# Rotary embedding applied in token rows, score products in four row groups, and row maxima in halves, in a fused attention and mixture-of-experts kernel

## The diff under test

Normed queries and keys lie side by side in one row tile (XK, 320 columns). VectorE multiplies it by two tables in token rows (turn, transposed once at the start through TensorE); GpSimd adds the two products with the halves of the second one swapped. The sum is transposed by two transposes and one key product per 64 output rows, and ScalarE copies the bank. Key norms come from sums of squares per chunk of tiles. Raw scores use 32 rows per product in four banks. Row maxima come in two halves through one bank. GpSimd writes the bf16 key blocks. The order of the stages changes, and the pipeline has one more step.

```diff
-        XH = keep(at, "XH", [P, 2, 2, D], f32)
-        KH = keep(at, "KH", [P, 2, 2, P], f32)
-        rp = keep(at, "rp", [P, 2, 3 * P], f32)
-        QKT = keep(at, "QKT", [P, 2, 3, P], f32)
-        KBD = keep(at, "KBD", [P, 2, 2, G * S], f32)
+        QK = D + KV
+        XK = keep(at, "XK", [P, 2, QK], f32)
+        turn = keep(at, "turn", [P, 2, QK], f32)
+        rp = keep(at, "rp", [P, 2, QK], f32)
+        QKR = keep(at, "QKR", [P, 2, QK], f32)
...
-        plain_ps, swap_ps, max_ps, sc_ps, pv_ps, mix_ps = B[0], B[1], (B[2], B[3]), (B[4], B[5]), B[6], B[7]
+        qk_ps, max_ps, sc_ps, pv_ps, mix_ps = B[0], B[1], (B[2], B[3], B[4], B[5]), B[6], B[7]
...
-        FIRST, LOOP0, LOOP1, LAST = -2, 8, 30, TILES + 7
+        FIRST, LOOP0, LOOP1, LAST = -2, 10, 30, TILES + 8
         DRAIN = TILES + 1
         X_CHUNKS = [(0, 1), (1, 4), (4, 8), (8, 16), (16, TILES)]
+        RK_AT = (-2, -1, 2, 6, 9)
...
+                if isinstance(t, int) and t in RK_AT:
+                    c = RK_AT.index(t)
+                    lo, hi = X_CHUNKS[c]
+                    pool.wait_ge(ssq_done, c + 1)
+                    pool.tensor_tensor(rk[:, lo:hi, 0], ssq[:, lo:hi], neghalf[:, lo:hi], ALU.pow).then_inc(rk_done, 1)
...
+                    pool.wait_ge(kbd_done, u + 1)
+                    after(pool, maxb_scored, u - 1)
+                    pool.tensor_tensor(KA[0:S, q, :, :].rearrange("p b (g k) -> p b g k", g=2),
+                                       KBD[0:S, q, :, :].unsqueeze(2).to_broadcast([S, 2, 2, 2 * S]),
+                                       pmask[0:S, :].unsqueeze(1).unsqueeze(3).to_broadcast([S, 2, 2, 2 * S]), ALU.mult).then_inc(ka_done, 1)
+
...
-                    pool.tensor_tensor(QKT[:, q, :, :].rearrange("p a b -> p (a b)"), rp[:, 0, :], rp[:, 1, :], ALU.add).then_inc(qkt_done, 1)
+                    after(pool, qk_transposed, u - 1)
+                    for h in range(2):
+                        pool.tensor_tensor(halves(QKR[:, q, :])[:, :, h, :], halves(rp[:, 0, :])[:, :, h, :],
+                                           halves(rp[:, 1, :])[:, :, 1 - h, :], ALU.add).then_inc(summed, 1)
...
-                    act.activation(KA[0:S, q, :, :], KBD[0:S, q, :, :], ACT.Copy).then_inc(ka_done, 1)
...
+                    act.activation(QT[:, q, :, :].rearrange("p a b -> p (a b)"), qk_ps[:, 0:3 * P], ACT.Copy).then_inc(q_copied, 1)
...
+                if active(t, 2):
+                    u, q = t - 2, p
+                    act.wait_ge(scored, u + 1)
+                    after(act, pv_done, u - 1)
+                    act.activation(PT[:, q, :, :, :, :].rearrange("p n a b c -> p (n a) (b c)"),
+                                   PS[:, 2:6, 0:2 * P], ACT.Exp).then_inc(probs_done, 1)
...
+                if isinstance(t, int) and t == -1:
+                    pe.wait_ge(tables, 7)
+                    for v in range(2):
+                        for k in range(3):
+                            last = pe.transpose(sc_ps[v][:, k * P:(k + 1) * P], ropet[:, v, k, :], ident[:, :])
+                    last.then_inc(rope_t, 1)
+
                 if active(t, 0):
                     u, q = t, p
                     if isinstance(t, int) and t == 1:
                         keep_warm(WARM[1])
-                    pe.wait_ge(swap_done, (u + 1) * 2)
-                    pe.wait_ge(khat_done, (u + 1) * 3)
-                    after(pe, roped, u * 2)
-                    for v, bank in ((0, plain_ps), (1, swap_ps)):
-                        for nl in range(NL):
-                            pe.transpose(bank[:, nl * P:(nl + 1) * P], XH[:, q, v, nl * P:(nl + 1) * P], ident[:, :])
-                        last = pe.transpose(bank[:, 2 * P:3 * P], KH[:, q, v, :], ident[:, :])
+                    pe.wait_ge(summed, (u + 1) * 2)
+                    after(pe, q_copied, u)
+                    for nl in range(NL):
+                        pe.transpose(qk_ps[:, nl * P:(nl + 1) * P], QKR[:, q, nl * P:(nl + 1) * P], ident[:, :])
+                    for nh in range(NH):
+                        last = pe.matmul(qk_ps[nh * S:(nh + 1) * S, 2 * P:3 * P], QKR[:, q, D:QK], ident[:, :], start=True, stop=True)
                     last.then_inc(qk_transposed, 1)
-                if (active(t, 7) or active(t, 2)) and active(t, 5):
+
+                if (active(t, 8) or active(t, 2)) and active(t, 5):
                     after(pe, x1_done, t - 4)
-                if active(t, 7):
-                    u, q = t - 7, (p + 1) % 2
+                if active(t, 8):
+                    u, q = t - 8, p
                     pe.wait_ge(z_done, u + 1)
                     for c in range(2):
                         last = pe.transpose(mix_ps[:, c * P:(c + 1) * P], Z[:, q, c * P:(c + 1) * P], ident[:, :])
                     last.then_inc(z_transposed, 1)
...
-                                pe.matmul(sc_ps[nh][:, col:col + P], KBD[rows, q, b, gp * P:(gp + 1) * P],
-                                          QKT[rows, q, 0:NL, b * S:(b + 1) * S], start=(b == 0 and gp == 0), stop=False,
-                                          skip_group_check=True)
...
+                def row_maxima(nh, scored_sem):
+                    q = (p + 1) % 2
+                    for b in range(2):
+                        last = pe.matmul(max_ps[:, b * 256:(b + 1) * 256], QA[:, q, nh, b, :], KA[:, q, b, :],
+                                         start=True, stop=True)
+                    last.then_inc(scored_sem, 1)
+
+                if active(t, 1):
+                    u = t - 1
+                    if isinstance(t, int) and u == 0:
+                        keep_warm(WARM[2])
+                        pe.wait_ge(const_b, 3)
+                    pe.wait_ge(ka_done, u + 1)
+                    pe.wait_ge(qa_done, (u + 1) * 2)
+                    after(pe, maxb_done, u)
+                    row_maxima(0, maxa_scored)
+
+                if active(t, 2):
+                    u, q = t - 2, p
+                    pe.wait_ge(maxb_done, u + 1)
+                    if active(t, 8):
+                        pe.wait_ge(zt_done, t - 7)
+                    if isinstance(t, int) and u == 0:
+                        pe.wait_ge(const_b, 5)
+                    pe.transpose(mixb[0:16, 0:P], MX[:, q, :], identb[:, :]).then_inc(max_transposed, 1)
+
+                    after(pe, probs_done, u)
+                    pe.wait_ge(q_copied, u + 1)
+                    for b in range(2):
+                        for blk in range(4):
+                            rows = slice(32 * blk, 32 * blk + 32)
+                            last = pe.matmul(sc_ps[blk][:, b * P:(b + 1) * P], KBD[rows, q, b, :], QT[rows, q, 0:NL, b * S:(b + 1) * S],
+                                      start=(b == 0), stop=False, skip_group_check=True)
+                    last.then_inc(raw_scored, 1)
+                    pe.wait_ge(mm_done, u + 1)
 
...
+                if active(t, 2):
+                    for b in range(2):
+                        for blk in range(4):
+                            last = pe.matmul(sc_ps[blk][:, b * P:(b + 1) * P], pick[:, ((blk // 2) * 2 + b) * 2 + blk % 2, :], MM[:, p, :],
+                                             start=False, stop=True, skip_group_check=True)
+                    last.then_inc(scored, 1)
+
+                if active(t, 1):
+                    pe.wait_ge(maxa_done, t)
+                    row_maxima(1, maxb_scored)
...
+                dve.wait_ge(rope_t, 1)
+                dve.tensor_copy(turn[:, 0, :], sc_ps[0][:, 0:QK]).then_inc(tables, 1)
+                for h in range(2):
+                    dve.tensor_copy(halves(turn[:, 1, :])[:, :, h, :], halves(sc_ps[1][:, 0:QK])[:, :, 1 - h, :]).then_inc(tables, 1)
...
+                def row_max(u, q, nh, scored_sem, done):
+                    dve.wait_ge(scored_sem, u + 1)
+                    after(dve, max_transposed, u - 1)
+                    dve.tensor_reduce(MX[:, q, nh * 8:(nh + 1) * 8], max_ps.rearrange("p (a k) -> p a k", k=S), AX.X, ALU.max).then_inc(done, 1)
...
+                if not rolled and t in RK_AT:
+                    c = RK_AT.index(t)
+                    lo, hi = X_CHUNKS[c]
+                    after(dve, ssq_done, c)
+                    dve.tensor_tensor(csq[:, 0:(hi - lo) * KV], C[:, lo:hi, :].rearrange("p n c -> p (n c)"),
+                                      C[:, lo:hi, :].rearrange("p n c -> p (n c)"), ALU.mult).then_inc(csq_done, 1)
+                    dve.wait_ge(csq_done, c * 2 + 1)
+                    dve.tensor_reduce(ssq[:, lo:hi], csq[:, 0:(hi - lo) * KV].rearrange("p (n c) -> p n c", c=KV), AX.X, ALU.add).then_inc(csq_done, 1)
+                    dve.wait_ge(csq_done, c * 2 + 2)
+                    dve.tensor_scalar(ssq[:, lo:hi], ssq[:, lo:hi], 1.0 / KV, RMS_EPS, ALU.mult, ALU.add).then_inc(ssq_done, 1)
+
...
+                    dve.tensor_tensor(XK[:, q, D:QK], C[:, u, :], rk[:, u, :].to_broadcast([P, KV]), ALU.mult).then_inc(khat_done, 1)
...
```

(239 more changed lines are left out.)

48 lines of the change are left out of this document (14 added, 34 removed).

## The computation

```python
q = _rms_norm(q, q_norm_w)          # q is the layer norm of x, 256 wide
k = _rms_norm(k, k_norm_w)          # 64 wide
q = q * cos + _rotate_half(q) * sin
k = k * cos + _rotate_half(k) * sin
scores = jnp.einsum('bgnqd,bgkd->bgnqk', qg, k) * scale
scores = jnp.where(causal, scores, -1e30)
attn = jax.nn.softmax(scores, axis=-1)
out = jnp.einsum('bgnqk,bgkd->bgnqd', attn, v)
return out @ w_out.T
```

## Baseline

| | us |
|---|---|
| median of 3 runs (lowest, highest) | 342.84 (340.88, 345.86) |
| profiled execution, its span | 342.36, 340.3 |
| TensorE busy | 308.2 (91%) |
| VectorE busy | 257.0 (76%) |
| ScalarE busy | 207.8 (61%) |
| GpSimd busy | 194.5 (57%) |

### Profiler output for the unedited kernel

The page is one execution under the profiler, slowest core; times in us unless marked ns, Lnnn a source line. Parts: engine busy times, 40 slices in busy tenths (PEclk is TensorE's granted clock), DMA queues, the critical chain, the costliest instruction groups (busy, mean ns, idle before and its releaser), DMA issues.

```text
span 340.3 us, 9831 instructions
## 1 busy us (share of the span) xinstructions
PE 308.2 (91%) x3017; PEld 226.6 (67%) x3017; DVE 257.0 (76%) x844; ACT 207.8 (61%) x448; POOL 194.5 (57%) x276
## 2 busy tenths in 40 slices
PE   7779898999999999999999999999999989999950
PEld 5556676777777777767777665365555668999940
DVE  4899999999898999899997523496999436555530
ACT  2577687687878787787878745778454143333320
POOL 3756665657565666656475212605557837676671
PEclk9899999999999999999999999999999999999995
DMA  6904841121212121111212212289574848999442
GB/s 173 254 18 86 250 141 43 37 66 38 66 39 66 38 59 45 51 52 37 67 38 70 70 37 75 95 244 211 61 86 50 98 89 220 288 288 241 49 60 31
DMA packets 54999, 34.26 MB, mean 101 GB/s; under 512 B 30080, under 2 KB 51952, under 8 KB 54976
## 3 DMA queue, kind: packets, MB, share of 16 engines
q1 hardware_dynamic: 48640, 26.49, 28.5%
q0 software_dynamic: 6336, 7.47, 15.2%
HBM read 19.01 MB, written 14.94 MB: 100 GB/s over the span
## 4 chain that ended last, share of the span: by engine, by line
PE 30%; issue 21%; POOL 19%; DVE 13%; DMA 12%; ACT 2%; POOLq 1%; SPq 0%; DVEq 0%; ACTq 0%
PE PS L743 12%; DMA out<-YE,idx_out 9%; POOL QKT L410 6%; POOL rstd L400 5%; PE PS L814 4%; POOL XH L389 3%; PE PS L821 3%; DVE rp L1022 2%; DVE MX L1041 2%; POOL KBD L237 2%; DVE KH L1032 2%; PE PS L732 2%; PE PS L854 2%; PE PS L717 1%; PE PS L750 1%
## 5 line engine op out<-in xcount | busy, mean ns | idle before, releaser
L389 POOL TENSOR_TENSOR XH<-XH,zero 128x128 f32<-128x128 f32 x64 | 28.1, 459 | 56.1 <-ACT XH L494 56.1
L400 POOL TENSOR_TENSOR rstd<-var_in,neghalf 128x3 f32<-128x3 f32 (+2 forms) x40 | 31.0, 774 | 24.9 <-DVE negmean L1006 18.9
L743 PE MATMUL PS<-ZT,WS 128*112 128x512 f32 (+1 forms) x96 | 44.4, 600 | 0.0
L1041 DVE TENSOR_REDUCE MX<-PS 128x16 bf16<-128x1024 f32 x32 | 38.9, 1217 | 4.2 <-PE PS L699 4.2
L677 PE MATMUL PS<-QKT,KBD 64*128 64x128 f32 x512 | 37.2, 285 | 0.0
L732 PE MATMUL PS<-WO,OT 128*128 128x256 f32 x128 | 36.2, 405 | 0.5 <-issue 0.5
L525 ACT ACTIVATE Z<-X,shift,rstd 128x256 f32 (+1 forms) x32 | 19.2, 600 | 25.2 <-POOL shift L402 25.2
L410 POOL TENSOR_TENSOR QKT<-rp 128x384 f32<-128x384 f32 x32 | 32.8, 1026 | 3.0 <-PE PS L685 0.6
L531 ACT ACTIVATE PT<-PS 128x1024 f32<-128x1024 f32 x32 | 32.2, 1007 | 2.4 <-PE PS L685 2.4
L677 PEld LDWEIGHTS PS<-QKT,KBD 64*128 64x128 f32 x512 | 31.1, 188 | 2.2
L1022 DVE TENSOR_TENSOR rp<-PS,ropet 128x384 f32<-128x384 f32 x64 | 32.1, 542 | 0.0
(11 more groups left out here) (184 smaller groups left out, 740.8 us busy)
## 6 DMA issues: line engine op xcount, KB each, us to landing
W<-w SPq DMA_DIRECT2D x16, 352.0 KB, 4.4
z_rows<-Z SPq DMA_DIRECT2D x32, 128.0 KB, 1.8
out<-X SPq DMA_DIRECT2D x32, 128.0 KB, 1.7
out<-ZT POOLq DMA_DIRECT2D x12, 256.0 KB, 5.6
VBD<-ctx SPq DMA_DIRECT2D x128, 8.0 KB, 2.0
X<-x SPq DMA_DIRECT2D x1, 2048.0 KB, 11.5
W<-w SPq DMA_DIRECT2D x16, 112.0 KB, 4.6
X<-x SPq DMA_DIRECT2D x1, 1024.0 KB, 5.9
```

Of the source, the lines that this page charges most:

```text
L389: pool.tensor_tensor(hs[:, :, 1 - h, :], xs[:, :, h, :], zero[:, :].unsqueeze(1).to_broadcast([P, 16, 8]), ALU.add).then_inc(swap_done, 1)
L400: pool.tensor_tensor(rstd[:, q, lo:hi], var_in[:, q, lo:hi], neghalf[:, lo:hi], ALU.pow).then_inc(rstd_done, 1)
L743: last = pe.matmul(B[bank][0:hi - lo, :], WS13[:, c, lo:hi], ZT[:, c, cols], start=(c == 0), stop=(c == 1))
L1041: dve.tensor_reduce(MX[:, q, :], PS[:, 2:4, :].rearrange("p n (a k) -> p (n a) k", k=S), AX.X, ALU.max).then_inc(max_done, 1)
```

## Expected

It took a ring nearly all on ScalarE to bound the tile at 5.15 us: 20 us gained over 32 tiles, less 2 each for drain, start and key norms, net 14, giving 329 us, range 318 to 340.

## Timing with the edit

Slower: a run takes 1.7% more time than it did.

The changed kernel takes 349.32 us (median; 348.74 to 350.11) against 343.73 us (four executions, 340.88 to 345.86): a ratio of 1.017, 95% interval 1.009 to 1.025. So it is slower, but not clearly by more than 2%. Forecast was 329 us. The profiled execution took 350.11 us, its span is 348.0 us.

What follows compares the result with a forecast made beforehand.

Steps and rivals of the forecast that it cites:

- A tile gets shorter: Steady part of the run: a tile takes 5.15 us in place of 5.79, 20 us gained over 32 tiles.
- A loop of hand-overs, nearly all on ScalarE: Per tile: exponential, value products, maxima transpose, negation, log, copies, exponential; ScalarE's 4.5 us and about 0.5 waiting for products.
- Key norms in bulk: Key norms taken in bulk on VectorE: estimated to cost 2 us against the gain.
- A longer start: Start of the kernel, with rope tables turned through TensorE: estimated to cost 2 us.
- One more step in the drain: End of the pipeline, one more step to drain: estimated to cost 2 us.
- The way to the other side: Split maxima and GpSimd's sums ahead of transposes hold tiles at 5.8 us; about 348 us; no separate chance given.

## Afterwards

### Why the prediction was wrong

The main cause of the slower time is the key norms taken in bulk, for chunks of 4, 8 and 16 tiles in three early steps of the pipeline. GpSimd's power for a chunk (the reciprocal norms) stands ahead of the key copy that TensorE needs for the current tile, and waits for VectorE's sums. With the norms of tiles 4 to 31 set to 1.0 at the start, and their sums and powers left out, the kernel took 333.5 us in place of 349.3. With the same sums and powers all done, but the sums at the end of earlier steps and the power behind the key copy, it took 337.7. So about 11 of the 15.8 us are the place of this work in the streams; the other 4 are what is left of their cost, most of it where VectorE is held by the sums of 16 tiles (one step of 9.4 us, which takes 4.9 with the norms preset).

- **A tile gets shorter: right, and a little too much.** The forecast was 5.15 us a tile after 5.79. Measured from step to step it is 5.28 after 5.81, about 17 us over 32 tiles in place of 20. VectorE came out at 4.56 us a tile (43.21 of 50 us busy), where 4.75 was forecast; raw scores at 0.75 us in place of 1.16, where about half was forecast.
- **A loop of hand-overs, nearly all on ScalarE, sets the step at 4.5 us of work and some waiting: left open.** ScalarE is busy for 4.67 us a tile (44.20 of 50 us) and waits about 0.5 in nearly every step (8.1 us in 17 waits between 60 and 170 us), but for a transpose of TensorE, not for value products. (The forecast's 4.5 and 0.5 make 5.0; it took 5.15 without saying where the rest comes from.) In the same steps VectorE's rope product waits for ScalarE (7.5 us in 18 waits) and TensorE's transposes for GpSimd's sums (3.4 us in 16, at most 0.3). So a loop with waits runs through all four engines, while TensorE's records cover 47.88 of 50 us. Which part of it sets the 5.28 us was not tried.
- **Key norms in bulk cost 2 us: this is the step that failed.** They were priced as work on VectorE alone. Even its sums for the three chunks are busy for 5.1 us, and the powers on GpSimd for 5.6; but the price is the wait they hand on. For 16 tiles it is the sums (2.6 us), then a power (2.91 us), then the key copy (1.03 us), and TensorE is idle for 6.3 us. After it the granted clock is at 1.2 GHz from 76.10 to 80.60 us, and the next step takes 7.4 us. By the starts of the first maxima products, against those of the run with preset norms, the chunks of 4, 8 and 16 tiles cost about 4.7, 4.4 and 8.6 us (these two profiled executions are 18.0 us apart, the medians 15.8).
- **A longer start costs 2 us: right in kind, priced at half.** The rope tables now stand ahead of the first product, sum and transpose. With the tables set to a constant at the start, and the work that makes them left out, the kernel took 345.0 us, 4.3 less.
- **One more step in the drain costs 2 us: right.** From the last normalised attention tile to the end it takes 136.5 us (211.5 to 348.0) in place of 134.8 (205.5 to 340.3).
- **The way to the other side had nearly the right time by the wrong cause.** It put 348 us down to a loop of split maxima and GpSimd's sums that holds every step at 5.8 us. TensorE does wait for those sums in most steps, but at most 0.3 us, and the step is 5.28 us all the same; three early steps and the start cost more than all steps together gained. That its time came close is luck. With norms and tables both preset the kernel took 329.3 us, close to the forecast of 329, but with that work left out.

Summed: 17 us gained over the steps, 15.8 and 4.3 lost by norms and tables, 1.7 by the drain: 4.8 us slower, where the medians say 5.6.

The Trainium skill, "TensorE: Matmul & The Clock Gate", section "What's actually happening", has TensorE at 1.2 GHz when cold and 2.4 GHz when warm. The trace agrees: four pieces of the output projection took 2.08 us behind the long wait, at a granted clock of 0.50, and 1.13 us where it was full.

### What to carry to other kernels

Work taken out of each step and done in bulk is priced by what stands behind it in the in-order stream of its engine, not by its busy time alone (here 15.8 us, against 5.1 us busy on VectorE and 5.6 on GpSimd): ask which instruction of the current tile waits while the bulk work waits for its own input. Put it behind that instruction and early enough to be done a step ahead, which brought 11.6 us back here; pieces that fit the engine's idle time per step might bring back more, but were not tried. A gain per step has to be set against the start and the few odd steps, which an average over the steady part does not show.

### What the runs showed of the hardware

GpSimd's power grows with the columns: 0.57 us for 1, 0.86 for 3, 1.02 for 4, 1.65 for 8 and 2.91 for 16.

Two VectorE products with both inputs in SBUF were stretched where they ran beside GpSimd's key copy (1.03 us): the 64-column key scaling took 1.05 us from 75.08 us on, with the copy from 75.01 us, where 0.23 is usual; the squares of 1024 columns took 1.94 us beside it and 1.20 alone. The Trainium skill, "SBUF — State Buffer", section "Who interferes with whom", says that VectorE and GpSimd share one pair of ports as an exclusive lock, and that a VectorE instruction with two SBUF inputs contends with a GpSimd instruction that reads SBUF. The traces agree with it: the delays of 0.82 and 0.74 us are close to what was left of the copy when each product began, 0.96 and 0.85 us.
